# A first stage in two parts: norm, gates and rates of the first 512 tokens ahead of the others

## The chip, the cores and the metric

The kernel runs on one core of one Trainium2 chip. The metric is the device time of the program in microseconds (us), from its start to the last result written; of several executions the median is taken. A core has five engines with an instruction queue each, worked off in order: TensorE (PE in the profile), VectorE (DVE), ScalarE (ACT), GpSimd (POOL) and SyncE (SP), which here only issues transfers. They meet through semaphores.

## The reference

One layer on x of 2048 tokens and 512 features: a layer norm, a gated delta-rule attention with 16 value heads, and a mixture of two of eight feed-forward experts whose silu gates the attention's output.

```python
xn = _layernorm(x, axis=-1)
mixed = _causal_conv_silu(xn @ W_qkv, conv_w)        # q, k: 8 heads of 128; v: 16 of 128
z = xn @ W_z
beta = jax.nn.sigmoid(xn @ W_b)
g = -jnp.exp(A_log) * jax.nn.softplus(xn @ W_a + dt_bias)
# per token: S = S * exp(g); v_adj = (v - k @ S) * beta; S = S + k v_adj; o = q @ S
o = o * lax.rsqrt(mean(o * o) + EPS) * norm_weight * jax.nn.silu(z)
s = o @ W_out
router_logits = xn @ gate_w.T
_, sel = jax.lax.top_k(router_logits.sum(axis=0), TOP_K)   # two experts for all tokens
# out = sum over the two of softmax weight * (gelu(xn @ w1 + b1) @ w2 + b2)
x = x + s * silu(out)
```

## The kernel before, in words

Everything is in one program with an order written out by hand: one function for each engine lists its instructions, and each waits for counts of named semaphores. There is no planner; what stands first in a queue runs first, and what stands behind a waiting instruction waits with it.

*First stage.* x comes in eight parts of two tiles of 128 tokens (`x_in`). VectorE takes the statistics of a part (`stats_of`, L1122 to L1127), GpSimd raises the variance to the power -0.5 (L1481) and normalises the two tiles in place (L1484), TensorE turns each tile (`turn_x`, L304), ScalarE copies it to `xn_hi` (L736), and VectorE forms the remainder `xn_lo` (`low_part`, L1132); products are made of three terms of such high and low parts (L290 to L292). Four tiles, 512 tokens, make a block of tokens. Of each, a small projection of 40 columns (`small`) gives beta, the decay input and the router's logits; it is turned back (`turn_ab`, L321) and copied to `ab`. When all 2048 tokens are there, VectorE makes the gates of all at once (`gates`, L1143 to L1162), 256 columns wide: a softplus by a series of eleven steps, and beta. Sums of logits (L343) pick the experts (`router`). From the gates come the rates: sums over a chunk of 128 tokens by three matmuls (`gate_sums`), exponents on ScalarE, a turn (`turn_rates`, L337), and four stores to memory (`eg_dram`, `dec_dram`, L1796 and L1797), from where they come back spread over all partitions (E, L1643; `decb`).

*Attention.* 32 steps, one for each of 8 key heads and 4 token blocks, in a pipeline of four stages. Block b is: k and q projected and convolved (`convolve`, L1200); pair matrices of k with k and q (`pair_matrices`, L420); norms of the keys (`key_norms`, L1220 to L1231), a running product of the growth E (`scan`, L1204), and the products CP (`pairs`, L1241, semaphore CP counts four per block); the diagonal blocks of CP are stored (`store_blocks`: half on SyncE L1665, half on ScalarE L910), loaded again spread (`load_blocks`, L1672, `A_in`) and inverted on GpSimd in 31 rounds of two instructions (`eliminate`, L1528 and L1530). In the next step the inverse V is stored (`store_inverse`, on SyncE L1679 and ScalarE L917, in each queue behind the block store of the newer block) and loaded (`load_inverse`, L1688), joined to larger blocks on TensorE (`join_y32` and so on), and in the step after it the recurrence runs. Behind the attention comes the feed-forward, then the output.

*Around the change.* Before the steps start, VectorE has in its queue: all statistics and low parts, two convolutions of block 0, the gates, the router, k of block 1, the scans of block 0; then step 0 with key norms and pairs. GpSimd has all eight roots and sixteen normalises, then the weight splits of v (L1536), the clearing of VT and V64, the splits of z, and the steps. SyncE stores all rates, reads the numbers of the experts into registers (L1800) and then loads E.

## Time and profile before

| | us |
|---|---|
| median of 3 runs (lowest, highest) | 2161.2 (2160.35, 2166.19) |
| the profiled execution, its own time | 2165.89 |
| its span, first to last instruction | 2164.1 |
| TensorE busy | 2058.8 (95%) |
| VectorE, GpSimd, ScalarE busy | 1238.0, 966.1, 881.9 |

The span is from the first to the last instruction; the execution's time holds 1.8 us around it. The page cuts the span into 40 slices of 54 us and gives the busy share of each engine in tenths. The chain of waits follows the end of a stretch back to what released each step. The timeline lists instructions with start, duration and, in brackets, the idle time of the engine before them and what ended it. A group's "xN" rows merge N equal instructions.

### The profile page before, as it was taken

To read this page: it belongs to the slowest core of one execution; us is meant where nothing else is said; L and a number is where in the kernel's file an instruction comes from. 1 tells how busy PE (TensorE), PEld (TensorE's weight loads), DVE (VectorE), ACT (ScalarE), POOL (GpSimd) and SP (SyncE) were. 2 spreads that over 40 slices of the span, in tenths; PEclk is the share of its full clock that TensorE was granted. 3 is DMA by queue.
4 is the path that set the end of the run, shared out by engine and by line. 5 is a ranking of instruction groups with operands and counts; after the bars stand their busy time and mean duration, and the time that the engine had idled before them with its cause. 6 is when DMAs were issued, how large, how long until landed. Compare 5 with 4: busy or idle time off the path is not lost.

```text
span 2164.1 us, 39542 instructions
## 1 busy us (share of the span) xinstructions
PE 2058.8 (95%) x13994; PEld 1744.7 (81%) x13994; DVE 1238.0 (57%) x2875; ACT 881.9 (41%) x2476; POOL 966.1 (45%) x2295
## 2 busy tenths in 40 slices
PE   5479999999999999999999999999999999999999
PEld 3368888888888888888888878888888888887887
DVE  5657777777687777777776473333334433364221
ACT  2335555556465564555545432222223322232111
POOL 7276776768677776777776411001101121010001
PEclk9689999999999999999999999999999999999999
DMA  3234354434536344343434120000100111022331
GB/s 107 49 52 98 76 93 89 88 92 80 94 80 100 84 93 89 82 96 88 98 63 98 46 94 30 20 20 30 30 20 20 39 30 49 0 87 89 117 118 58
DMA packets 218996, 150.68 MB, mean 70 GB/s; under 512 B 113200, under 2 KB 200112, under 8 KB 216752
## 3 DMA queue, kind: packets, MB, share of 16 engines
q1 hardware_dynamic: 183984, 143.95, 27.9%
q10 hardware_dynamic: 34816, 4.20, 1.3%
q8 instruction: 112, 1.84, 0.4%
q14 instruction: 84, 0.69, 0.1%
HBM read 118.48 MB, written 29.62 MB: 68 GB/s over the span
## 4 chain that ended last, share of the span: by engine, by line
PE 56%; POOL 14%; issue 13%; DMA 8%; DVE 3%; SPq 3%; ACT 1%; ACTq 0%; POOLq 0%; DVEq 0%
PE bank L290 15%; PE bank L292 14%; PE bank L291 14%; POOL V L1530 4%; POOL prod L1528 4%; DMA VT<-v_dram 4%; PE bank L522 2%; PE bank L513 2%; DMA decb<-dec_dram 2%; PE bank L496 1%; PE bank L420 1%; PE bank L532 1%; PE bank L504 1%; POOL qd L1510 1%; POOL x_in L1484 1%
## 5 line engine op out<-in xcount | busy, mean ns | idle before, releaser
L1528 POOL TENSOR_TENSOR prod<-A_in,V 128x60 f32<-128x60 f32 (+24 forms) x992 | 295.6, 298 | 223.7 <-DMA A_in<-a_dram 158.3
L1530 POOL TENSOR_TENSOR V<-V,prod 128x60 f32<-128x60 f32 (+24 forms) x992 | 301.9, 304 | 77.7
L1584 POOL TENSOR_TENSOR ffn_w_lo<-ffn_raw,ffn_w_hi 128x1024 fp32r<-128x1024 f32 x32 | 76.7, 2398 | 497.3 <-ACT ffn_w_hi L1009 497.3
L1019 ACT ACTIVATE hid<-bank,bias 128x512 f32<-128x512 f32 x128 | 88.0, 687 | 467.2 <-PE bank L292 467.2
L1386 DVE TENSOR_TENSOR h_lo<-hid,h_hi 128x512 fp32r<-128x512 f32 x128 | 90.1, 707 | 314.3 <-ACT h_hi L1026 314.3
L1399 DVE SCALAR_TENSOR_TENSOR gate_acc<-bank,rw,gate_acc 128x512 f32<-128x512 f32 x256 | 190.4, 749 | 76.6 <-PE bank L292 69.9
L290 PE MATMUL bank<-ffn_w_hi,h_hi 128*128 128x512 f32 x512 | 202.7, 396 | 6.0 <-DVE gate_acc L1399 5.0
L290 PE MATMUL bank<-xn_hi,ffn_w_hi 128*128 128x512 f32 x512 | 202.1, 395 | 0.0
L292 PE MATMUL bank<-ffn_w_hi,h_lo 128*128 128x512 f32 x512 | 201.8, 394 | 0.0
L291 PE MATMUL bank<-ffn_w_lo,h_hi 128*128 128x512 f32 x512 | 201.8, 394 | 0.0
L292 PE MATMUL bank<-xn_hi,ffn_w_lo 128*128 128x512 f32 x512 | 201.1, 393 | 0.0
L291 PE MATMUL bank<-xn_lo,ffn_w_hi 128*128 128x512 f32 x512 | 200.6, 392 | 0.0
L1286 DVE SCALAR_TENSOR_TENSOR S<-S,total,bank 128x128 f32<-128x128 f32 x256 | 77.2, 342 | 165.9 <-PE bank L522 165.5
L290 PE MATMUL bank<-w_hi_z,xn_hi 128*128 128x256 f32 x512 | 156.9, 306 | 3.9 <-DVE cvx_v L1200 3.6
L292 PE MATMUL bank<-w_hi_z,xn_lo 128*128 128x256 f32 x512 | 146.1, 285 | 0.0
L291 PE MATMUL bank<-w_lo_z,xn_hi 128*128 128x256 f32 x512 | 146.0, 285 | 0.0
L1200 DVE SCALAR_TENSOR_TENSOR cvx_v<-bank,taps,cvx_v 128x512 f32<-128x512 f32 x192 | 142.8, 744 | 5.3 <-ACT cvx_v L800 0.8
L1204 DVE TENSOR_TENSOR_SCAN E<-E,cst 128x256 f32<-128x256 f32 x128 | 92.9, 766 | 57.3 <-DMA E<-eg_dram 57.3
L290 PEld LDWEIGHTS bank<-ffn_w_hi,h_hi 128*128 128x128 f32 x512 | 96.7, 189 | 28.9 <-issue 6.8
L292 PEld LDWEIGHTS bank<-ffn_w_hi,h_lo 128*128 128x128 f32 x512 | 96.6, 189 | 22.6
L291 PEld LDWEIGHTS bank<-ffn_w_lo,h_hi 128*128 128x128 f32 x512 | 96.8, 189 | 22.2
L292 PEld LDWEIGHTS bank<-xn_hi,ffn_w_lo 128*128 128x128 f32 x512 | 96.0, 188 | 22.0
(217 smaller groups left out, 5235.2 us busy)
## 6 DMA issues: line engine op xcount, KB each, us to landing
E<-eg_dram SPq DMA_DIRECT2D x64, 256.0 KB, 7.7
A_in<-a_dram SPq DMA_DIRECT2D x32, 512.0 KB, 3.9
decb<-dec_dram SPq DMA_DIRECT2D x128, 128.0 KB, 4.5
og_dram<-og SPq DMA_DIRECT2D x64, 256.0 KB, 2.2
ffn_raw<-w SPq DMA_DIRECT2D x32, 512.0 KB, 3.6
og_in<-og_dram SPq DMA_DIRECT2D x16, 1024.0 KB, 5.4
w_raw<-group_w SPq DMA_DIRECT2D x48, 256.0 KB, 7.7
x_in<-x SPq DMA_DIRECT2D x8, 512.0 KB, 7.0
```

The lines of the kernel that those rows point to most:

```text
L290: pe.matmul(ps, lh, rh, start=first, stop=False)
L291: pe.matmul(ps, lh, rl, start=False, stop=False)
L292: return pe.matmul(ps, ll, rh, start=False, stop=last)
L1019: act.activation(hid[:, i % 2, :], bank[i % 4][:, :], ACT.Gelu_apprx_tanh, bias=bias1[:, k, f * NF + ft:f * NF + ft + 1]).then_inc(S_["gel ...
L1200: dve.scalar_tensor_tensor(cv[:, at], P_BANK[kind][:, :], taps[:, 4 * gr + n, j:j + 1], cv[:, at], MUL, ADD).then_inc(S_[f"conv_{kind}"], 1)
L1204: dve.tensor_tensor_scan(E[:, c, :], E[:, c, :], C["ident2"], 0.0, MUL, ADD).then_inc(S_["E"], 1)
L1286: r = dve.scalar_tensor_tensor(S[:, h, :], S[:, h, :], total[:, cg, h0 + h:h0 + h + 1], bank[K_BANK][:, h * HD:(h + 1) * HD], MUL, ADD)
L1386: dve.tensor_tensor(h_lo[:, hb, ft, :], hid[:, i % 2, :], h_hi[:, hb, ft, :].bitcast(f32), SUB).then_inc(S_["h_lo"], 1)
L1399: dve.scalar_tensor_tensor(gate_acc[:, t, :], bank[4 + c][:, :], rw[:, k, t:t + 1], gate_acc[:, t, :], MUL, ADD).then_inc(S_["acc"], 1)
L1528: pool.tensor_tensor(prod[:, 0:m, 0:n], column, V[:, vb, 0:m, j:j + 1].to_broadcast([P, m, n]), MUL).then_inc(S_["product"], 1)
L1530: pool.tensor_tensor(V[:, vb, 0:m, j + 1:B32], V[:, vb, 0:m, j + 1:B32], prod[:, 0:m, 0:n], ADD).then_inc(S_["solve_step"], 1)
L1584: pool.tensor_tensor(fw[m, "lo", n % 2][:, :], raw[:, i % 2, :], fw[m, "hi", n % 2][:, :].bitcast(f32), SUB).then_inc(S_["ffn_lo"], 1)
```

## The change

The tokens of the first block get their norm, small projection, gates and rates as part 0 (`GATES = ((0, CPS), (CPS, NT))`); the other 1536 tokens are part 1. Step 0 of the attention is taken out of the loop and written into the first stage: pair matrices, key norms, scans, pairs, block store and 20 of 31 elimination rounds of block 0 stand ahead of the gates of part 1. The normalise moves from GpSimd to VectorE; GpSimd keeps the roots, the eighth behind the first four rounds of elimination. The sums of the logits are made on VectorE first (`score_parts`), one matmul instead of sixteen. The rates leave in two goes, two stores and then four; the numbers of the experts are read in step 30. `turn_x` goes round three banks instead of four, and some buffers lie elsewhere.

```diff
+GATES = ((0, CPS), (CPS, NT))
@@ tensor
+            def gate_sums(p):
+                pe.wait_ge(S_["softplus"], p + 1)
+                flat = g[:, :, :].rearrange("p t h -> p (t h)")[:, gate_cols(p)]
+                for n, name in enumerate(("upto", "after", "ones")):
+                    pe.matmul(gate_bank(p, n), C[name], flat, start=True, stop=True).then_inc(S_["sums"], 1)
...
             def join_y32(b):
...
+                else:
+                    pe.wait_ge(S_["exp_sum"], 6)
+                    pe.wait_ge(S_["rows"], 2)
+                    pe.wait_ge(S_["router"], 1)
...
-            for t in range(NT):
+            for t in range(CPS + 1):
                 turn_x(t)
...
+            pe.wait_ge(S_["sw_lo"], 1)
+            small(0)
+            turn_x(5)
+            turn_ab(0)
+            project_k(-1)
+            turn_x(6)
+            project_q(-1)
+            turn_x(7)
             pe.wait_ge(S_["constants1"], 16)
+            gate_sums(0)
+            turn_rates(0)
+            turn_x(8)
+            turn_x(9)
+            turn_q(0)
+            pair_matrices(-1, 0)
+            small(1)
+            turn_x(10)
+            turn_ab(1)
+            turn_x(11)
+            project_k(0)
+            pair_matrices(0, 1)
+            project_q(0)
+            for t in range(12, NT):
+                turn_x(t)
+            small(2)
+            turn_ab(2)
+            project_v0(0)
+            small(3)
+            turn_ab(3)
+            pair_matrices(0, 0)
+            gate_sums(1)
+            turn_rates(1)
             score_sums()
...
-            for st in range(NU + 1):
...
+            for st in range(1, NU + 1):
                 attention_step(st)
@@ vector
+            def normalise(t):
+                dve.wait_ge(S_["rstd"], t // TPX + 1)
+                dve.tensor_scalar(x_in[:, t, :], x_in[:, t, :], moments[:, t, 0:1], rstd[:, t:t + 1], SUB, MUL).then_inc(S_["xn"], 1)
...
+            stats_of(0)
+            stats_of(1)
+            normalise_part(0)
+            stats_of(2)
+            normalise_part(1)
+            low_parts(0)
+            normalise_part(2)
+            low_parts(1)
+            for n in range(2):
+                split_weights(n)
+            stats_of(3)
+            normalise_part(3)
+            low_parts(2)
             dve.wait_ge(S_["gate_in"], 48)
+            gate_start(0)
+            stats_of(4)
+            gate_series(0)
+            normalise_part(4)
+            low_parts(3)
             convolve(0, "k")
             convolve(0, "q")
-            gates()
+            stats_of(5)
+            normalise_part(5)
+            low_parts(4)
+            stats_of(6)
+            normalise_part(6)
+            low_parts(5)
...
+            key_norms(0, 0)
...
+            query_norms(0)
+            convolve(1, "k")
+            stats_of(7)
+            normalise_part(7)
+            low_parts(6)
+            convolve(1, "q")
+            low_parts(7)
+            convolve(0, "v0")
+            gate_start(1)
+            score_parts()
+            gate_series(1)
             router()
-            convolve(1, "k")
             for c in range(CPS):
-                scan(0, c)
+                scan(1, c)
@@ gpsimd
-                for t in range(q * TPX, (q + 1) * TPX):
-                    pool.tensor_scalar(x_in[:, t, :], x_in[:, t, :], moments[:, t, 0:1], rstd[:, t:t + 1], SUB, MUL).then_inc(S_["xn"], 1)
...
+            eliminate(0, 0, 4)
+            root(7)
+            eliminate(0, 4, 12)
+            lengths(0)
+            eliminate(0, 12, 20)
@@ sync
+            sp.wait_ge(S_["rows_zero"], 1)
+            store_rates(0, 0, CPS)
+            sp.wait_ge(S_["rows_out"], 32)
             load_growth(0, 0)
             load_growth(0, 1)
+            load_begin(0)
+            for n in range(4, len(PARTS)):
+                load_part(n)
+            store_blocks(0, (0, 1, 2, 3))
+            load_blocks(0)
+            sp.wait_ge(S_["rows_zero"], 2)
+            store_rates(0, CPS, 2 * CPS)
+            store_rates(2, 2 * CPS, NT)
+            sp.wait_ge(S_["rows_out"], 96)
+            load_growth(1, 0)
+            load_growth(1, 1)
```

VectorE's queue before, from the end of the router to the pairs of block 0 (CP is written by L1220 and L1241, E is the growth):

```order
L1200 SCALAR_TENSOR_TENSOR cvx_k<-bank,taps,cvx_k 128x512 x3
L1204 SCALAR_TENSOR_TENSOR E<-E,cst 128x256 x4
L1279 MEMSET S 128x256
L1220 SCALAR_TENSOR_TENSOR CP,norms<-bank,cst 128x128 x2
L1224 TENSOR_SCALAR norms<-norms 128x2
L1226 RECIPROCAL inv_n<-norms 128x2
L1228 TENSOR_TENSOR c_neg<-neg_beta,inv_n 128x4
L1231 TENSOR_TENSOR c_rem<-c_neg,remain 128x4
L1241 SCALAR_TENSOR_TENSOR CP<-bank,c_neg,E 128x2x128 x4
```

and in the changed kernel, what stands directly behind the last pairs and the query norm of block 0; L1171 to L1176 are the statistics of part 7, L1180 the normalise, L1185 the low parts, L1261 convolutions, L1198 the begin of the second gates:

```order
L1261 SCALAR_TENSOR_TENSOR cvx_k<-bank,taps,cvx_k 128x512 x3
L1171 BN_STATS stats<-x_in 128x6
L1173 BN_AGGR moments<-stats 128x2
L1171 BN_STATS stats<-x_in 128x6
L1173 BN_AGGR moments<-stats 128x2
L1176 TENSOR_SCALAR rstd<-moments 128x2
L1180 TENSOR_SCALAR x_in<-x_in,moments,rstd 128x512 x2
L1185 TENSOR_TENSOR xn_lo<-bank,xn_hi 128x4x128 x2
L1261 SCALAR_TENSOR_TENSOR cvx_q<-bank,taps,cvx_q 128x512 x3
L1185 TENSOR_TENSOR xn_lo<-bank,xn_hi 128x4x128 x2
L1261 SCALAR_TENSOR_TENSOR cvx_v<-bank,taps,cvx_v 128x512 x3
L1198 TENSOR_TENSOR tmp<-ab,dtb 128x192
```

The pairs of block 0 stand now ahead of the last two tiles' norm, the second gates and the router, which were all ahead of them.

GpSimd's queue before, from the last part's root (L1481) and normalise (L1484) to the first round of elimination (L1528, L1530):

```order
L1481 TENSOR_TENSOR rstd<-rstd,powers 128x2
L1484 TENSOR_SCALAR x_in<-x_in,moments,rstd 128x512 x2
L1536 TENSOR_TENSOR w_lo_v<-w_raw,w_hi_v 128x512 x2
L1488 MEMSET VT 128x2048
L1489 MEMSET V 128x512
L1536 TENSOR_TENSOR w_lo_z<-w_raw,w_hi_z 128x4x128 x2
L1528 TENSOR_TENSOR prod<-A_in,V 128x31
L1530 TENSOR_TENSOR V<-V,prod 128x31
```

and in the changed kernel, from root 6 (L1585) through the weight splits (L1637) to root 7 behind the fourth round:

```order
L1585 TENSOR_TENSOR rstd<-rstd,powers 128x2
L1637 TENSOR_TENSOR w_lo_v<-w_raw,w_hi_v 128x512 x2
L1637 TENSOR_TENSOR w_lo_z<-w_raw,w_hi_z 128x4x128 x2
L1629 TENSOR_TENSOR prod<-A_in,V 128x31
L1631 TENSOR_TENSOR V<-V,prod 128x31
L1629 TENSOR_TENSOR prod<-A_in,V 128x30
L1631 TENSOR_TENSOR V<-V,prod 128x30
L1629 TENSOR_TENSOR prod<-A_in,V 128x29
L1631 TENSOR_TENSOR V<-V,prod 128x29
L1629 TENSOR_TENSOR prod<-A_in,V 128x28
L1631 TENSOR_TENSOR V<-V,prod 128x28
L1585 TENSOR_TENSOR rstd<-rstd,powers 128x2
```

The normalises have left GpSimd, and the last root has moved behind four rounds of elimination, which wait for the load of `A_in`.

## Rows read from the trace of the kernel before

**Rows 1.** The page, busy tenths of TensorE in 40 slices.
```profile
PE   5479999999999999999999999999999999999999
```

**Rows 2.** Chain of waits, 0 to 165 us: start, duration, what.
```profile
65.06 0.43 PE bank L292
...
74.31 2.02 DMA dec_dram<-rows
...
98.07 1.70 DMA a_dram<-CP
99.79 3.92 DMA A_in<-a_dram
...
127.83 0.56 SPq L1679
...
132.49 10.06 DMA VT<-v_dram
```

**Rows 3.** Three lines by themselves: durations min/median/max in ns, first and last start.
```profile
L1484 POOL TENSOR_SCALAR x_in<-x_in,moments,rstd x16: 2072/2076/2080, 7.9 to 44.5; 128x512 f32<-128x512 f32 x16
...
L1377 DVE TENSOR_SCALAR gate_acc<-bias,rw x16: 476/478/2566, 1254.3 to 1293.5; 128x512 f32<-128x512 f32 x16
...
L1153 DVE SCALAR_TENSOR_TENSOR tmp<-tmp x8: 424/426/1443, 61.8 to 67.0; 128x256 f32<-128x256 f32 x8
```

**Rows 4.** Timeline of VectorE, 0 to 165 us: start, duration, line.
```profile
4.87 0.69 DVE L1122 BATCH_NORM_STATS2 stats<-x_in 128x6 f32<-128x512 f32 x1 [4.87 <-DMA x_in<-x]
...
30.92 0.68 DVE L1122 BATCH_NORM_STATS2 stats<-x_in 128x6 f32<-128x512 f32 x1
...
32.73 0.68 DVE L1132 TENSOR_TENSOR xn_lo<-bank,xn_hi 128x512 fp32r<-128x512 f32 x1
...
58.80 1.75 DVE L1148 RECIPROCAL tmp<-tmp 128x256 f32<-128x256 f32 x1
...
68.40 0.43 DVE L1156 SCALAR_TENSOR_TENSOR g<-tmp,arate 128x256 f32<-128x256 f32 x1
...
83.28 1.27 DVE L1204 TENSOR_TENSOR_SCAN E<-E,cst 128x256 f32<-128x256 f32 x2 [5.23 <-DMA E<-eg_dram]
86.00 1.27 DVE L1204 TENSOR_TENSOR_SCAN E<-E,cst 128x256 f32<-128x256 f32 x2 [1.45 <-DMA E<-eg_dram]
...
92.52 0.29 DVE L1220 SCALAR_TENSOR_TENSOR CP<-bank,cst 128x128 f32<-128x128 f32 x1 [2.23 <-PE bank L420]
...
93.74 1.66 DVE L1241 SCALAR_TENSOR_TENSOR CP<-bank,c_neg,E 128x256 f32<-128x256 f32 x4
95.31 2.32 DVE L1200 SCALAR_TENSOR_TENSOR cvx_q<-bank,taps,cvx_q 128x512 f32<-128x512 f32 x3
```

**Rows 5.** Timeline of GpSimd, the same stretch.
```profile
41.58 0.72 POOL L1481 TENSOR_TENSOR rstd<-rstd,powers 128x2 f32<-128x2 f32 x1
...
61.73 2.68 POOL L1536 TENSOR_TENSOR w_lo_v<-w_raw,w_hi_v 128x512 fp32r<-128x512 f32 x2 [15.19 <-ACT w_hi_v L785]
...
106.31 0.28 POOL L1528 TENSOR_TENSOR prod<-A_in,V 128x54 f32<-128x54 f32 x1
```

**Rows 6.** Timeline of SyncE, issues of transfers.
```profile
77.74 0.90 SPq L1643 DMA_DIRECT2D E<-eg_dram  x2
...
95.43 0.82 SPq L1665 DMA_DIRECT2D a_dram<-CP  x2
```

**Rows 7.** Timeline of TensorE, the same stretch.
```profile
10.15 1.09 PE L304 MATMUL bank<-cst,x_in 128*128 128x128 f32 x4 [10.15 <-POOL x_in L1484]
...
41.28 0.48 PE L290 MATMUL bank<-xn_hi,w_hi_q 128*128 128x512 f32 x1
...
44.16 0.60 PE L304 MATMUL bank<-cst,x_in 128*128 128x128 f32 x4
...
53.96 0.43 PE L321 MATMUL bank<-cst,ab_T 40*128 40x40 f32 x4 [0.67 <-ACT ab_T L742]
```

**Rows 8.** Timeline of ScalarE, a table load.
```profile
63.80 1.28 ACT L764 ACT_TABLE_LOAD   x1
```

More of the change, by code:

```diff
@@ L152, in build @@
         p1 = ExitStack()
-        cst1 = alloc(p1, "cst1", [given - kept])
-        C.update({n: cst1[:, a - kept:b - kept] for n, (a, b) in where.items() if kept <= a < given})
         x_in = alloc(p1, "x_in", [NT, D])
@@ L322, in turn_ab @@
                 i.then_inc(S_["ab_turned"], 1)
-            def gate_sums():
-                pe.wait_ge(S_["softplus"], 1)
-                flat = g[:, :, :].rearrange("p t h -> p (t h)")
-                pe.matmul(bank[6][:, 0:NT * HEADS], C["upto"], flat, start=True, stop=True).then_inc(S_["sums"], 1)
-                pe.matmul(bank[3][:, 0:NT * HEADS], C["after"], flat, start=True, stop=True).then_inc(S_["sums"], 1)
-                pe.matmul(bank[4][:, 0:NT * HEADS], C["ones"], flat, start=True, stop=True).then_inc(S_["sums"], 1)
@@ L334, in turn_rates @@
                 for n, src in enumerate((eg, decay)):
                     flat = src[:, :, :].rearrange("p t h -> p (t h)")
-                    for half in range(2):
-                        i = pe.transpose(bank[5][:, (2 * n + half) * P:(2 * n + half + 1) * P], flat[:, half * P:(half + 1) * P], C["ident"])
+                    part = flat[:, CPS * HEADS * p:CPS * HEADS * (p + 1)]
+                    i = pe.transpose(bank[6][0:CPS * HEADS, n * P:(n + 1) * P], part, C["ident"])
+                    if p:
+                        i = pe.transpose(bank[6][:, (2 + n) * P:(3 + n) * P], flat[:, P:2 * P], C["ident"])
@@ L539, in attention_step @@
                     chain_keys(st - 2, 0)
-                if now and st:
+                if now:
                     turn_q(st)
@@ new lines, in gate_sum, with rates @@
+            def gate_sum(p, n):
+                dst = (decay, remain, total)[n][:, :, :].rearrange("p t h -> p (t h)")
+                act.wait_ge(S_["sums"], 3 * p + n + 1 if p else 3)
+                act.activation(dst[:, gate_cols(p)], gate_bank(p, n), ACT.Exp).then_inc(S_["exp_sum"], 1)
+            def rates(p):
+                r = slice(*GATES[p])
+                low = slice(0, CPS * HEADS)
+                act.wait_ge(S_["softplus"], p + 1)
+                act.activation(eg[:, r, :], g[:, r, :], ACT.Exp).then_inc(S_["exp_steps"], 1)
+                gate_sum(p, 0)
+                act.wait_ge(S_["rows_turned"], p + 1)
+                if p:
+                    act.wait_ge(S_["rows_out"], 32)
+                    act.copy(rows[:, 2:4, :], bank[6][:, 256:512].rearrange("p (a t) -> p a t", a=2))
+                act.copy(rows[low, 0:2, :], bank[6][low, 0:256].rearrange("p (a t) -> p a t", a=2)).then_inc(S_["rows"], 1)
+                act.wait_ge(S_["rows"], p + 1)
+                if p:
+                    act.copy(rows[:, 2, 0:1], C["zero"][:, 0:1])
+                act.copy(rows[low, 0, 0:1], C["zero"][low, 0:1]).then_inc(S_["rows_zero"], 1)
+                gate_sum(p, 1)
+                gate_sum(p, 2)
@@ L924, in attention_step @@
                     put_z64(st - 2)
-                if now and st:
+                if now:
                     squares_q(st)
@@ new lines, in low_part, with gate_step, gate_start @@
+                dve.tensor_tensor(xn_lo[:, :, dst], turn_bank(t)[:, :].rearrange("p (k c) -> p k c", k=ND), xn_hi[:, :, dst].bitcast(f32), SUB).then_inc(S_["xn_lo"], 1)
+            steps = 0
+            def gate_step(i):
+                nonlocal steps
+                steps += 1
+                i.then_inc(S_["softplus_steps"], 1)
+                dve.wait_ge(S_["softplus_steps"], steps)
+            def gate_start(p):
+                r = slice(*GATES[p])
+                dve.wait_ge(S_["ab_in"], (1, NSB)[p])
+                dve.tensor_tensor(y[:, r, :], a_[:, r, :], bc_heads(dtb, r.stop - r.start), ADD).then_inc(S_["beta"], 1)
+                dve.wait_ge(S_["beta"], 4 * p + 1)
+                gate_step(dve.tensor_scalar(g[:, r, :], y[:, r, :], 0.0, None, ALU.max))
@@ new lines, in vector @@
+            scan(0, 1)
+            pairs(0, 0)
+            pairs(0, 1)
+            key_norms(0, 1)
+            scan(0, 2)
+            scan(0, 3)
+            pairs(0, 2)
+            pairs(0, 3)
+            query_norms(0)
[9 more added lines that the diff above has]
+            gate_series(1)
@@ L1476, in gpsimd, with root @@
         def gpsimd(pool):
-            def normalise(q):
+            def root(q):
                 r = slice(q * TPX, (q + 1) * TPX)
@@ L1743, in attention_step @@
                     sp.wait_ge(S_["proj_q"], NU)
+                    sp.wait_ge(S_["router"], 1)
+                    index.extend(sp.value_load(expert[0:1, k:k + 1], min_val=0, max_val=EXPERTS - 1) for k in range(TOP))
                     load_ffn(0, 1, index)
```

299 lines of the change are left out of this document (142 added, 157 removed).

## The prediction

> **What bounds the kernel now.** I read the busy slices first: TensorE is at nine tenths or more from the fourth slice to the end, only the first three (some 160 us) have gaps [rows 1]. A change of the first stage can therefore win only what it takes off the time until TensorE fills, and it wins that once, as a shift of all that follows. The chain of waits of that stretch says what TensorE waits for [rows 2]. Step 0 stores the blocks of its pair matrices (landing from 98.07), loads them back (99.79 to 103.71), GpSimd eliminates, and at 127.83 the inverse is stored; the last of four loads of it lands at 142.55, joins follow, and TensorE is full from there on. So the point that counts is the store of block 0's inverse at 127.83: it and what is queued behind it on SyncE and ScalarE (load of block 1, growth of block 2, the loads of the inverse, silu of v1) move together. In the kernel before it waits for the elimination. SyncE and ScalarE issue it behind the block store of step 1, so in the changed kernel it needs both: V of block 0, and CP of block 1 (all eight of its pair products). I walk both.
>
> **The pace of the normalise step.** GpSimd takes 2.07 us a tile; a TENSOR_SCALAR of VectorE of the same 128x512 size with one tensor and a per-partition scalar takes 0.48 us [rows 3], 0.40 from start to start. Two pointer scalars in one instruction are not in the trace; bounds are 0.40 and the 2.07 of GpSimd, and I take 0.40, the same form and engine.
>
> **CP of block 0, by VectorE's queue.** It is nearly always busy up to there, so its instructions add up [rows 4]. First x at 4.87. Seven parts of statistics at 1.81 (30.92 to 32.73): 12.7. Fourteen tiles at 0.40: 5.6. Twelve low parts and two weight splits at 0.60 (0.68 less the overlap): 8.4. Gates of 512 tokens, 64 columns wide: eleven scalar-tensor steps (0.29 at 128 columns, 0.43 at 256, so 0.22, plus 0.04 between), two reciprocals (1.75 at 256, some 0.55 here) and eight short ones: 6.0. Two convolutions at 2.25: 4.5. Three times the normalise follows its own statistics directly and waits for GpSimd's root, 0.72 [rows 5] and two hand-overs: 2.9. Two halves of key norms (92.52 to 93.74, 1.22), two scans (1.25) and pairs (1.6): 8.1, and between them the trip to TensorE, 2.23. Waits for x and for ScalarE's copies, an estimate: 1.0. Sum 56.2. The first gates' growth rates are no bound: softplus is ready at some 29, and with the path of the fifth stretch below (15.5) E is in by 45, while VectorE comes to its scan at 49. Removed here are the gates of all 2048 tokens, the router and a convolution in front of the pairs, and the score sums on TensorE.
>
> To this the shared-access terms are added. Two of the eight L1153 took 1.44 instead of 0.43 us [rows 3], just while GpSimd ran the two weight splits of L1536 (61.73 to 64.41) [rows 5]: a VectorE instruction with two tensors in SBUF waited out a GpSimd one of 1.3 us. In the changed kernel GpSimd has these splits right behind root 6, where VectorE normalises tiles 12 and 13. That a TENSOR_SCALAR waits likewise is shown nowhere; bounds 0 and 2 x 1.02, and I take 2.0, since the neighbour is the same instruction: CP of block 0 at 58.2, against 95.4 before.
>
> **From there to root 7.** All four block stores are now SyncE's: three issues at 0.41 [rows 6], then 1.70 to land; the load back and four rounds of elimination 6.52 (99.79 to 106.31) [rows 2, 5]; then the root of part 7, which stands behind them, 0.8. Together 10.3: 68.5. This is the wait that the order adds: VectorE has its statistics of part 7 some 4.5 us after CP and stands about 6 us at normalise of tiles 14 and 15, with low parts 12 to 15, a convolution of q, one of v0 and all gates of the other 1536 tokens behind it.
>
> **From root 7 to the second gates.** Normalise 0.5, eight transposes 1.9 (1.09 for four, less the overlap); the small projection of tokens 1024 to 1535; its copy and turn 1.1 (0.67 and 0.43); v0 of block 0; the last small projection; copy, turn and copy 1.5 [rows 7]. Twelve matmuls of 512 columns take 2.88 (41.28 to 44.16) or, where TensorE stood before, 12 x 0.43 = 5.1 [rows 2, 7]. The first group comes after a gap of some 10 us: 4.0, between the two; the next two 2.88. That is 14.8; tiles 14 and 15 meet the elimination on GpSimd, 0.28 a product: 0.5. At 83.8 the second gates begin.
>
> **The second gates.** Add, absolute value, a table load of 1.28 [rows 8] and exponent: 2.45. The series at 192 columns: eleven steps at 0.40, a reciprocal of 1.35, five at 0.29: 7.2. Elimination of block 0 still runs on GpSimd for its first half; each of the two-tensor steps may wait for one of 0.3, so 0 to 3.5, and I take 1.5, since only part of them meet. Softplus at 95.0.
>
> **Rates out and back.** From softplus (end 68.83) to the last rate store landed (76.33) it was 7.5 [rows 2, 4]; 0.25 less as pair matrices no longer stand in between. The read of the expert numbers that filled 76.33 to 77.74 is gone to step 30. Load of the growth to the second scan, 77.74 to 86.00: 8.26 [rows 4, 6]. Together 15.5: 110.5.
>
> **CP of block 1.** Two scans, clearing S, key norms, pairs, TensorE, key norms, pairs: 1.27 + 0.2 + 1.22 + 1.6 + 2.23 + 1.22 + 1.6 = 9.3, so 119.8. The elimination of block 0 has ended long before (68.5 and some 21 us of the remaining rounds), so the store of the inverse now waits for CP of block 1 and two issues, 0.9: 120.7 against 127.83. **The shift is 7.1 us.** The profiled execution would go from 2165.89 to 2158.8; it lies 4.7 above the median of 2161.2, so the runs should show 2154.1. Hidden: the router and its choice of experts (behind rates and growth of block 1, 15 us), the other statistics and roots, weight splits of v and z on GpSimd (between root 6 and the landing of A), the x tiles' bank now one of three (their low parts are done two tiles earlier), the added waits of join_y32 on router, rows and sums (past by then). Moved SyncE work, growth 0, V's start and two weight loads, is issued before CP of block 0.
>
> The Trainium skill, "SBUF — State Buffer", section "Who interferes with whom", says that a VectorE instruction with two SBUF inputs, or in a mode that uses both port pairs as tensor_scalar can, contends with a GpSimd instruction that reads SBUF, and the second to start blocks for the other's whole length. The 1.44 of L1153 agrees for two inputs; no run here shows it for tensor_scalar. By it tiles 12 and 13 would lose the 2.0 taken above, and without it the shift would be 9.1.
>
> **Rivals.**
> - The shared-access terms (2.0, 0.5, 1.5) don't come: shift 11.1, 2150.1. For it: the normalises may start first, and six of eight L1153 ran at 0.43. Against: two did not.
> - TensorE stays slow through the three groups behind root 7: 15.4 instead of 9.8, shift 1.5, 2159.7. For it: the twelve of block 1's k took 0.43 each throughout [rows 2]. Against: those of q at 41.28 did not.
> - Slower: VectorE's normalise with two pointer scalars runs at a price near GpSimd's. All sixteen tiles lie on the path: at 2.07 each 16 x 1.67 = 26.7, 2180.8. It eats the gain at 0.84 us a tile, and costs 0.3% of the time beyond 1.25. For it: no such form in the trace; against: L1377 at 0.48.
> - The change does not reach the end: what TensorE fills up with is ready no earlier, because the loads of the inverse take 10.06 [rows 2] among others and bunch worse: 2161. Against: they are issued in the same order behind the same stores.
>
> **How the numbers follow.** Forecast 0.50 (own range 2150 to 2158), no shared-access loss 0.20, slow TensorE 0.18, slow normalise 0.07, no effect 0.05. Within 0.3% (6.5 us, about what can be told from no change) lie a good third of the forecast's own cases, 0.19, with the third and the fifth: 0.42. Faster 0.31 + 0.20 = 0.51. Slower 0.07. The sum rests on some sixty hand-overs, so I let the range go from 2147 (no losses, shorter waits) to 2163.
>
> **What would show it.** Normalise of VectorE at 0.48; CP of block 0 done near 58; GpSimd's eighth root after four rounds, near 68, with VectorE idle about 6 us before tile 14; a normalise of 12 or 13 over 1.3; second softplus near 95; CP of block 1 near 120 with the first rounds idle on GpSimd between 90 and the next load; the inverse stored right behind. Wrong would be: the store still waiting for the elimination, CP of block 0 above 65, or growth of block 1 not the last thing that block 1's pairs wait for.

## The result, and the profile after

| | before | changed |
|---|---|---|
| median, us (lowest, highest; 20 runs each) | 2164.16 (2153.43, 2175.17) | 2155.13 (2148.94, 2163.59) |
| ratio, 95% interval | | 0.9961 (0.9949 to 0.9973) |
| the same, timed again | | 0.9960 (0.9947 to 0.9973) |
| profiled execution, its span | 2165.89, 2164.1 | 2154.04, 2152.0 |

The change makes the kernel faster by 8.4 us (5.8 to 11.0), by the ratio; the prediction was 7.1 us and 2154.1. That the absolute time also came within 1 us is partly chance: the prediction took 7.1 from 2161.2, the median of three runs before, and over twenty runs that median is 2164.16. Of TensorE's busy tenths the first three slices still have the gaps, as before [rows 1], with one 8 in the middle, and the chain of waits still goes through the load of block 0's inverse [rows 2], which now lands at 135.82 (125.72 and 10.10) instead of 142.55:

```profile
PE   5479999999999999999999899999999999999999
```

```profile
61.97 1.69 DMA a_dram<-CP
63.67 3.83 DMA A_in<-a_dram
71.42 2.08 PE bank L316 x8
...
102.95 7.54 DMA E<-eg_dram
...
120.34 2.13 DMA a_dram<-CP
125.72 10.10 DMA VT<-v_dram
```

What has gone from this chain is GpSimd's elimination: before, it filled the chain from 104 to 128; now the second gates' rates, growth and pairs fill it. Of GpSimd only roots are left in it.

The timeline of VectorE (start, duration, line, in brackets the idle time before and what ended it) answers [rows 4]: the normalise of tiles 10 to 15 (L1180), the last of block 0's products CP (L1302), whose end is called the growth columns of block 0 below, the second gates (L1198 to L1217), growth and pairs of block 1.

```profile
39.51 2.91 DVE L1180 TENSOR_SCALAR x_in<-x_in,moments,rstd 128x512 f32<-128x512 f32 x2 [0.81 <-POOL rstd L1585]
...
46.25 2.91 DVE L1180 TENSOR_SCALAR x_in<-x_in,moments,rstd 128x512 f32<-128x512 f32 x2 [0.82 <-POOL rstd L1585]
...
58.94 1.63 DVE L1302 SCALAR_TENSOR_TENSOR CP<-bank,c_neg,E 128x256 f32<-128x256 f32 x4
...
70.73 1.00 DVE L1180 TENSOR_SCALAR x_in<-x_in,moments,rstd 128x512 f32<-128x512 f32 x2 [6.04 <-POOL rstd L1585]
...
85.16 0.50 DVE L1198 TENSOR_TENSOR tmp<-ab,dtb 128x192 f32<-128x192 f32 x1 [1.17 <-ACT ab L772]
...
89.50 0.36 DVE L1210 TENSOR_TENSOR tmp<-tmp 128x192 f32<-128x192 f32 x1
89.89 0.36 DVE L1211 TENSOR_TENSOR tmp<-tmp 128x192 f32<-128x192 f32 x1
90.29 0.26 DVE L1212 TENSOR_SCALAR tmp<-tmp 128x192 f32<-128x192 f32 x1
90.58 3.11 DVE L1214 SCALAR_TENSOR_TENSOR tmp<-tmp 128x192 f32<-128x192 f32 x8
...
94.51 0.36 DVE L1217 SCALAR_TENSOR_TENSOR g<-tmp,arate 128x192 f32<-128x192 f32 x1
...
110.51 1.27 DVE L1265 TENSOR_TENSOR_SCAN E<-E,cst 128x256 f32<-128x256 f32 x2 [1.41 <-DMA E<-eg_dram]
...
118.25 1.65 DVE L1302 SCALAR_TENSOR_TENSOR CP<-bank,c_neg,E 128x256 f32<-128x256 f32 x4
```

GpSimd in the same stretch [rows 5]: the fill of VT, v's weight splits, root 7, a step of the elimination beside the second gates.

```profile
39.43 1.81 POOL L1589 MEMSET VT<- 128x2048 f32 x1
...
46.19 2.69 POOL L1637 TENSOR_TENSOR w_lo_v<-w_raw,w_hi_v 128x512 fp32r<-128x512 f32 x2
...
69.99 0.71 POOL L1585 TENSOR_TENSOR rstd<-rstd,powers 128x2 f32<-128x2 f32 x1
...
90.03 0.32 POOL L1631 TENSOR_TENSOR V<-V,prod 128x24 f32<-128x24 f32 x1
```

SyncE [rows 6]: the loads of growth, the block store of step 1, and behind it the store of block 0's inverse, the point on which the prediction rests.

```profile
102.54 0.89 SPq L1752 DMA_DIRECT2D E<-eg_dram  x2
...
119.93 0.82 SPq L1774 DMA_DIRECT2D a_dram<-CP  x2
120.80 1.23 SPq L1788 DMA_DIRECT2D v_dram<-V  x2
```

The store has moved from 127.83 to 120.80, by 7.0 us. The two pairs at 39.51 and 46.25 take 2.91 us where the pair at 70.73 takes 1.00: each has one of GpSimd's rows beside it. All sixteen normalises by themselves (durations min/median/max in ns):

```profile
L1180 DVE TENSOR_SCALAR x_in<-x_in,moments,rstd x16: 529/544/2459, 8.7 to 71.2; 128x512 f32<-128x512 f32 x16
```

### The profile page after: what moved, and what is told of

Read it like the earlier page. It is cut to its first block, busy times and chain, and to the rows that moved or that the text cites. A ratio compares the mean times of both kernels' runs of the same rounds, so it can differ in the third digit from the quotient of the medians.

```text
span 2152.0 us, 39542 instructions
## 1 busy us (share of the span) xinstructions
PE 2043.9 (95%) x13972; PEld 1732.3 (80%) x13972; DVE 1249.5 (58%) x2913; ACT 886.4 (41%) x2489; POOL 935.5 (43%) x2279
## 3 DMA queue, kind: packets, MB, share of 16 engines
q10 hardware_dynamic: 34272, 4.14, 1.3%
## 4 chain that ended last, share of the span: by engine, by line
PE 53%; POOL 14%; issue 14%; DMA 9%; DVE 5%; SPq 4%; ACT 1%; ACTq 1%; POOLq 0%; DVEq 0%
PE bank L303 14%; PE bank L305 14%; PE bank L304 14%; DMA VT<-v_dram 5%; POOL V L1631 5%; POOL prod L1629 4%; PE bank L531 1%; PE bank L540 1%; POOL qd L1611 1%; PE bank L514 1%; PE bank L434 1%; SPq L1797 1%; DMA A_in<-a_dram 1%; DMA decb<-dec_dram 1%; PE bank L550 1%
## 5 line engine op out<-in xcount | busy, mean ns | idle before, releaser
L1261 DVE SCALAR_TENSOR_TENSOR cvx_v<-bank,taps,cvx_v 128x512 f32<-128x512 f32 x192 | 142.9, 744 | 9.5 <-ACT cvx_v L835 5.0
```

The source lines that it names most:

```text
L1261: dve.scalar_tensor_tensor(cv[:, at], P_BANK[kind][:, :], taps[:, 4 * gr + n, j:j + 1], cv[:, at], MUL, ADD).then_inc(S_[f"conv_{kind}"], 1)
```

## Experiments

Theory: the time follows the store of block 0's inverse one to one. What sets the store is a chain through VectorE's normalise of tiles 10 to 13, the growth columns of block 0, root 7, the second gates and the pairs of block 1; the elimination of block 0, which set it before, has slack. Rivals: the move of the normalise alone, or the new order alone, makes the gain; or the elimination is still on the way. The runs were made in several goes, in which the kernel before had medians of 2152.8 to 2156.3; so versions are compared by their ratio to it, and not by absolute times.

**The changed kernel again.** No edit, for comparison with the versions that have one part undone or a cost added.

> The changed kernel as it is, timed again beside the others of this call, so that the kernels with one part undone or one cost added stand against it and not only against the kernel before. Theory: its profile repeats its landmarks to 0.5 us (growth columns of block 0 at 60.5, tile 14 at 70.7, second gates 85.2, store of the inverse 120.8), and its time is again 0.9961 of the kernel before, with 0.9949 to 0.9973 as the interval so far.

Ratio 0.9960, store at 121.07, tile 14 at 70.81. The landmarks of the first stage repeat to 0.5 us; farthest off are the second gates (85.65 for 85.16).

**Root 7 ahead of the elimination.**

> The changed kernel with one edit: GpSimd issues root 7 behind the last weight split and ahead of the whole elimination of block 0, instead of behind its fourth column. In the changed kernel VectorE stands 6.04 us ahead of the normalise of tile 14 (70.73), because root 7 (69.99, 0.71) is queued behind the wait for A_in (63.67 + 3.83) and four columns. Theory (the last two tiles' norm starts the chain that ends in the store of block 0's inverse, 120.80): the root ends about 65.4, right behind the second of its statistics (64.52 + 0.17), tile 14 is normalised at about 65.5, 5.2 us earlier, the second gates start near 80, the store comes near 115.6 and the whole takes about 2149.9 against 2155.1 of the changed kernel (about 0.9937 of the kernel before). Rival A (the elimination, whose start is unchanged and which runs to 91.8, or the projections of TensorE behind it set the second gates): tile 14 is early but the second gates stay at 85.2 and the time at 2155. Rival B (steps in the first attention steps take the gain): the store moves 5 us and the end less than 2.

```diff
-            eliminate(0, 0, 4)
             root(7)
-            eliminate(0, 4, 12)
+            eliminate(0, 0, 12)
```

VectorE, then SyncE:

```profile
65.40 1.00 DVE L1180 TENSOR_SCALAR x_in<-x_in,moments,rstd 128x512 f32<-128x512 f32 x2 [0.81 <-POOL rstd L1585]
```

```profile
116.13 1.24 SPq L1787 DMA_DIRECT2D v_dram<-V  x2
```

Tile 14 comes 5.3 us earlier, the store 4.7; the ratio is 0.9935 (0.9914 to 0.9956), near the 0.9937 expected. The wait that the prediction named (VectorE some 6 us ahead of tile 14) is on the path.

**GpSimd's fills and v's splits out of the way.**

> The changed kernel with one edit: GpSimd clears VT and V64 ahead of root 5, and splits v's weights ahead of root 6, so that neither runs while VectorE normalises tiles 10 to 13. In the changed kernel each of these two pairs takes 2.91 us (from 39.51 and 46.25) where a pair elsewhere takes 1.00; beside the first stands the fill of VT (39.43, 1.81), beside the second the split of v's weights (46.19, 2.69 for two). Theory (VectorE's normalise stands while GpSimd fills or subtracts, and VectorE's row sets the growth columns of block 0): both pairs take 1.0, the last growth column of block 0 (60.5) comes 3.0 to 3.8 earlier, everything behind it too, store of the inverse near 117, time about 2151.3 (0.9944 of the kernel before). Rival A (VectorE would wait for ScalarE's high parts or TensorE's turned tiles instead): the pairs fall to 1.0 but the growth columns come under 1 us earlier and the time stays within 1 us of 2155. Rival B (the pairs' 2.91 us has another cause than the two neighbours): they stay near 2.9 at a new place.

```diff
-            for q in range(6):
+            for q in range(5):
                 root(q)
             clear_inverse()
-            root(6)
+            root(5)
             for n in range(2, 4):
                 split_weights(n)
+            root(6)
```

VectorE, then SyncE:

```profile
39.99 1.00 DVE L1180 TENSOR_SCALAR x_in<-x_in,moments,rstd 128x512 f32<-128x512 f32 x2 [0.81 <-POOL rstd L1585]
...
44.82 1.00 DVE L1180 TENSOR_SCALAR x_in<-x_in,moments,rstd 128x512 f32<-128x512 f32 x2 [0.81 <-POOL rstd L1585]
```

```profile
117.05 1.24 SPq L1789 DMA_DIRECT2D v_dram<-V  x2
```

Both pairs fall to 1.00 and the store comes 3.75 us earlier: the neighbours were the cause, and each cost 1.9 us. The ratio is 0.9953; its interval (0.9935 to 0.9972) holds both the 0.9944 expected and the 0.9961 of the changed kernel, so here the store shows the effect and the time does not.

**Both edits.** First and second time:

> Both edits together: GpSimd's fills ahead of root 5, v's splits ahead of root 6, root 7 ahead of the elimination. Theory: the two add, because the first moves the growth columns of block 0 and the second takes root 7 off the way from them: tile 14 is normalised near 61.7 (70.73 in the changed kernel), the last growth column of block 1 (119.9) comes near 111, the store of the inverse (120.8) near 111.7, and the time is about 2146 (0.992 of the kernel before). Rival: the second gates are then set by TensorE's projections of the second half or by the elimination, which share neither edit: store near 115, time near 2150, as with the better of the two alone.

> The version with both edits (GpSimd's fills ahead of root 5, v's splits ahead of root 6, root 7 ahead of the elimination) timed again, since its first interval, 0.9886 to 0.9939, rests on 6 runs. Theory: its store of block 0's inverse comes again within 0.5 us of 112.3, 8.5 ahead of the changed kernel, and as the time follows the store, the ratio to the kernel before is 0.992 (0.996 less 8.5 of 2156). Rival (steps behind the first stage take part of it back): the store repeats, the ratio is 0.994 or more.

They add: tile 14 at 61.22, the store at 112.34 and, again, 111.22. The ratios are 0.9913 (0.9886 to 0.9939) and 0.9933 (0.9917 to 0.9949). The first interval lies wholly below those of the changed kernel (from 0.9949 and 0.9947), the second meets their lower ends. This version is faster than the kernel before by 14 to 19 us; that it is also faster than the changed kernel is shown by the first interval and, 8.5 and 9.6 us, at the store.

**A delay ahead of the second gates' series.**

> The changed kernel with about 30 small fills added on VectorE ahead of the second gates' series (87.77), each waiting for the one before; they write a buffer that is written again before it is read. By the nearest row, fills of 0.1 us on GpSimd and VectorE's smallest operations of 0.16 to 0.2, they take 4 to 6 us together; the profile gives the true sum D. Theory (a one-time shift: what delays the second gates delays all that follows, because TensorE is full from the first attention step on): the store of the inverse moves from 120.8 by D, and the time grows by D, to about 2160. Rival A (slack behind it, in the first attention step or in the feed-forward stage, takes it up): the store moves by D and the time by less than D/3. Rival B (the second gates aren't on the way to the store): the store stays at 120.8.

```diff
-                so, n = S_["router_steps"], 0
+                so, n = S_["router_steps"], 30
...
             score_parts()
+            for n in range(30):
+                dve.memset(pick[:, :, :], 0.0).then_inc(S_["router_steps"], 1)
+                dve.wait_ge(S_["router_steps"], n + 1)
             gate_series(1)
```

```profile
86.55 4.18 DVE L1543 MEMSET pick<- 128x16 f32 x30
90.76 0.29 DVE L1208 TENSOR_SCALAR tmp<-tmp 128x192 f32<-128x192 f32 x1
```

The first edit only moves the router's count of steps past the added ones. D, the sum of the fills, is 4.18 us, but L1208 no longer waits for ScalarE (1.38 us in the changed kernel, behind the table load), so 2.8 are left, and the store moves by 2.3 to 2.6, to 123.40. "By D" was wrong by that cover, which should have been taken off first. The ratio is 0.9977 (0.9960 to 0.9993), some 3.5 us above the changed kernel, with intervals that overlap: the store shows that the second gates are on the way, the time only agrees with it.

**Work on GpSimd inside the elimination.**

> The changed kernel with work added on GpSimd: after the twelfth column of block 0's elimination one fill and 20 additions over the whole buffer of products, which is written again before it is read. By the rows of GpSimd's other operations (0.32 for 76 elements, 0.75 for 256, 1.29 for 512) one addition takes 0.8 to 1.0 us, all about 18; the profile gives the sum. In the changed kernel the elimination ends at 91.8 and GpSimd then stands 34.88 us until 126.7. Theory (the elimination has slack, and VectorE's two-input steps of the second gates are not slowed by GpSimd beside them): the elimination ends near 110, the eight steps keep 3.1 us together (0.39 each), the store of the inverse stays at 120.8 and the time within 1 us of the changed kernel. Rival A (shared access, as the prediction had it with 1.5 us): GpSimd's wider operations run through the whole series, which grows by 1.5 to 3 us, and the store and the time by as much. Rival B (the elimination is on the way to the store): the time grows by 10 us and more.

```diff
             lengths(0)
+            pool.wait_ge(S_["solve_step"], 12)
+            pool.memset(prod[:, :, :], 0.0).then_inc(S_["half_pow"], 1)
+            for n in range(20):
+                pool.wait_ge(S_["half_pow"], n + 3)
+                pool.tensor_tensor(prod[:, :, :], prod[:, :, :], prod[:, :, :], ADD).then_inc(S_["half_pow"], 1)
+            pool.wait_ge(S_["half_pow"], 23)
             eliminate(0, 12, 20)
```

GpSimd, VectorE, SyncE:

```profile
77.17 13.75 POOL L1718 TENSOR_TENSOR prod<-prod 128x256 f32<-128x256 f32 x20
```

```profile
89.01 0.75 DVE L1210 TENSOR_TENSOR tmp<-tmp 128x192 f32<-128x192 f32 x1
89.79 0.66 DVE L1211 TENSOR_TENSOR tmp<-tmp 128x192 f32<-128x192 f32 x1
90.48 0.56 DVE L1212 TENSOR_SCALAR tmp<-tmp 128x192 f32<-128x192 f32 x1
91.08 3.25 DVE L1214 SCALAR_TENSOR_TENSOR tmp<-tmp 128x192 f32<-128x192 f32 x8
```

```profile
121.34 1.23 SPq L1794 DMA_DIRECT2D v_dram<-V  x2
```

One half of the theory holds: the elimination ends at 105.0 instead of 91.8, and the store stays (121.34), so it has slack. The other half fell. Beside GpSimd's additions of 256 elements VectorE's 0.36 became 0.75 and 0.66, and its 0.26 became 0.56; from the second gates to softplus (84.39 to 95.53) it took 11.1 us instead of 9.7. Of these 1.4 the store shows 0.5, because in this run the second gates had begun 0.8 earlier. In the changed kernel, beside the elimination's operations of 0.2 to 0.3 us, the same rows show 0.36, 0.36 and 0.26, as with GpSimd idle (L1217 at 94.51). The loss exists and depends on what GpSimd runs; which property of its operation decides (length, elements, operands) wasn't separated. The ratio, 0.9969 (0.9953 to 0.9985), can't be told from that of the changed kernel.

**One part alone: the normalise on VectorE in the old order.**

> The kernel before with one part of the change alone: the normalise of all 16 tiles is moved from GpSimd to VectorE, each part's behind the statistics of the part after it; the order is otherwise the old one, gates of all tokens at once. Theory (it is the move of the norm off GpSimd, 2.07 us a tile against 0.5, that brings the gates forward): GpSimd's row ends no longer at 46.5; tile 15 is normalised near 40, its low part (49.59 before) near 44, the gates (57.06 before) begin 5 to 7 us earlier, the store of block 0's inverse (127.83) as much, and the time falls by 5 to 7 us, to 0.997 of the kernel before: most of what the whole change brought. Rival (ScalarE's high parts, TensorE's turns and the convolutions between them pace the first stage, and only the new order in two parts brings the gain): the last low part moves less than 3 us, the time less than 2.

```diff
+                if 0 <= q - 1 < XPARTS:
+                    dve.wait_ge(S_["rstd"], q)
+                    for t in range((q - 1) * TPX, q * TPX):
+                        dve.tensor_scalar(x_in[:, t, :], x_in[:, t, :], moments[:, t, 0:1], rstd[:, t:t + 1], SUB, MUL).then_inc(S_["xn"], 1)
...
-                for t in range(q * TPX, (q + 1) * TPX):
-                    pool.tensor_scalar(x_in[:, t, :], x_in[:, t, :], moments[:, t, 0:1], rstd[:, t:t + 1], SUB, MUL).then_inc(S_["xn"], 1)
```

VectorE, GpSimd, SyncE:

```profile
51.36 0.42 DVE L1143 TENSOR_TENSOR tmp<-ab,dtb 128x256 f32<-128x256 f32 x1
```

```profile
121.36 0.22 POOL L1531 TENSOR_TENSOR V<-V,prod 128x8 f32<-128x8 f32 x1
```

```profile
121.60 1.21 SPq L1680 DMA_DIRECT2D v_dram<-V  x2
```

The gates begin at 51.36 (57.06 before), the elimination ends at 121.6 and the store starts at 121.60, 6.2 us earlier. The ratio is 0.9977 (0.9965 to 0.9990). The move alone brings the store nearly as far as the whole change, with the elimination still last.

**The other part alone: the new order with the normalise on GpSimd.**

> The changed kernel with that one part undone: its order in two parts stays, but GpSimd normalises all 16 tiles, each pair behind its root, as in the kernel before. By its rows a pair then takes 4.14 us on GpSimd behind a root of 0.72: tile 3 is done at 17.7 instead of 12.9, so the first gates come 4 to 5 us later (22.7 to about 27). VectorE loses 8.5 us of normalise and of waits for the roots between the first gates and the growth columns of block 0, so these come at about 58 instead of 60.5; root 7 then ends about 68.2, and tiles 14 and 15, 4.1 us on GpSimd, at 72.4 instead of 71.7. Theory (in the new order the place of the normalise is worth nothing, because the two gates' lateness is paid back on VectorE's row): store of the inverse within 1.5 us of 120.8 and time within 2 us of the changed kernel. Rival A (the 4 to 5 us of the first gates go through to the growth columns): store near 125 and time 4 to 5 us above the changed kernel, half of the change's gain lost. Rival B (most of the gain was the move): time back at the kernel before.

GpSimd takes the tiles of a part directly behind its root; `normalise` on VectorE is empty. VectorE, GpSimd, SyncE:

```profile
91.38 0.36 DVE L1197 TENSOR_TENSOR tmp<-ab,dtb 128x192 f32<-128x192 f32 x1 [1.17 <-ACT ab L772]
```

```profile
43.92 0.72 POOL L1584 TENSOR_TENSOR rstd<-rstd,powers 128x2 f32<-128x2 f32 x1 [8.43 <-DVE rstd L1176]
44.74 4.14 POOL L1587 TENSOR_SCALAR x_in<-x_in,moments,rstd 128x512 f32<-128x512 f32 x2
...
72.67 4.14 POOL L1587 TENSOR_SCALAR x_in<-x_in,moments,rstd 128x512 f32<-128x512 f32 x2
```

```profile
126.48 1.23 SPq L1790 DMA_DIRECT2D v_dram<-V  x2
```

The theory fell, and the path of rival A holds only in part. The first gates come 5.0 us later (27.93 for 22.96). The statistics of part 5 stand behind them in VectorE's queue (41.94 for 36.80), GpSimd waits 8.43 us for these, and only then normalises for 4.14. But VectorE pays back three of the five: the growth columns of block 0 end at 62.5 instead of 60.5, 2 us later. The larger part comes behind them, which neither the theory nor a rival had: tiles 14 and 15 take 4.14 us on GpSimd instead of 1.00, and TensorE, which now stands another 0.97 us between the turns of these two tiles, has a granted clock of 0.50 (1.2 GHz) until past 82 us, so that its first group of projections takes 5.0 us instead of 3.3. So the second gates begin at 91.38 instead of 85.16. The store comes at 126.48, as near to the kernel before as to rival A's 125; the ratio is 0.9980 (0.9964 to 0.9996). The new order needs the fast normalise; alone it brings 1.4 us at the store.

**Going on from the version with both edits: statistics in a gap.**

> That version with one thing more: VectorE takes the statistics of tiles 14 and 15 into its wait of 1.95 us for TensorE ahead of the second key norms of block 0 (50.3 to 52.2 in the version with both edits), GpSimd's root 7 comes ahead of z's weight splits, and VectorE normalises tiles 14 and 15 right behind the last growth column of block 0 (56.2) and ahead of the key convolution. By its rows: statistics 1.9 us, so the wait shrinks to nothing and the growth columns stay near 56.3; tile 14 is normalised near 56.3 instead of 61.2, that is 2.3 for the convolution, 1.9 for the statistics and 0.8 for the root earlier, 4.9 in all; the convolution's 2.3 us now stand behind it, ahead of the low parts, beside TensorE's turns and ScalarE's high parts. Theory (the norm of the last two tiles is what the second gates wait for): second gates near 72.5 instead of 77.4, store of the inverse near 107.4 instead of 112.3, ratio to the kernel before 0.9895. Rival (with the norm gone, ScalarE's weight casts and high parts, from 56.6 to 59.3 and 66.2, or TensorE's projections of the second half set the gates): store 110 or later, ratio 0.991 or more.

VectorE, GpSimd, TensorE:

```profile
56.57 2.62 DVE L1180 TENSOR_SCALAR x_in<-x_in,moments,rstd 128x512 f32<-128x512 f32 x2
```

```profile
56.24 2.67 POOL L1637 TENSOR_TENSOR w_lo_z<-w_raw,w_hi_z 128x512 fp32r<-128x512 f32 x2 [2.75 <-ACT w_hi_z L820]
```

```profile
62.15 1.11 PE L316 MATMUL bank<-cst,x_in 128*128 128x128 f32 x4 [3.59 <-DVE xn_lo L1185]
```

Tile 14 is normalised 4 to 5 us earlier, and nothing follows: TensorE's turn of tile 15 waits for the low part that now stands behind the key convolution, and the splits of z's weights meet the pair (2.62). Behind that wait of 3.59 TensorE's granted clock is 0.50 from 63 to 66 us, and eight of the next twelve matmuls take 0.43 instead of 0.23. Store 111.17, ratio 0.9914 (0.9895 to 0.9934).

**Low parts ahead of the convolution, splits behind the normalise.**

> The version with the statistics in the gap, with two more moves: VectorE takes the low parts of tiles 12 and 13 ahead of the key convolution, directly behind the normalise of tiles 14 and 15, and GpSimd's splits of z's weights wait until all 16 tiles are normalised. In the version before it the second gates did not move (76.33 against 76.19 without the early statistics): VectorE normalised tile 14 at 56.57, but TensorE's turn of tile 15 stood 3.59 us to 62.15 for the low part behind the convolution (59.19 to 61.4), and the pair took 2.62 us with the splits (56.24, 2.67) beside it. Theory (this queue order alone held the gain back): the pair takes 1.0, the low parts of 12 and 13 come at 57.7 instead of 61.4, the turn of tile 15 near 58.5, TensorE's projections of the small weights near 59.5 instead of 62.9, second gates near 73, store of the inverse near 108 instead of 111.2, ratio to the kernel before 0.990. Rival (the convolutions of the second block, now later, hold TensorE's or ScalarE's next steps): second gates at 75.5 or later, store above 110.5, ratio as before, 0.9914.

ScalarE, then TensorE:

```profile
64.28 0.63 ACT L852 ACTIVATE kqT<-cvx_q 128x512 f32<-128x512 f32 x1 [1.60 <-DVE cvx_q L1261]
64.82 1.05 ACT L762 CAST xn_hi<-bank 128x512 fp32r<-128x512 f32 x2
65.76 0.58 ACT L768 COPY ab_T<-bank 40x512 f32<-40x512 f32 x1
```

```profile
66.39 0.44 PE L336 MATMUL bank<-cst,ab_T 40*128 40x40 f32 x4 [4.30 <-ACT ab_T L768]
```

The rival was right: TensorE's small projection starts at 59.08 as expected, and then it waits 4.30 us for the copy of its result, which stands in ScalarE's queue behind the activations of block 1's convolutions. Behind this wait, too, the granted clock is 0.50 for a while (67.5 to 70 us). Second gates 76.05, store 110.84, ratio 0.9933 (0.9912 to 0.9954). Against the version with both edits neither run shows a gain in the time; a next attempt would have to move ScalarE's copy ahead, which wasn't tried.

**All runs beside each other.** The gain in time is 2156 us, about the median of the kernel before beside these runs, times one less the ratio, with its interval:

| run | store of the inverse earlier by | time shorter by |
|---|---|---|
| new order, GpSimd normalises | 1.4 | 4.3 (0.9 to 7.8) |
| delay of 4.18 added | 4.4 | 5.0 (1.5 to 8.6) |
| normalise alone | 6.2 | 5.0 (2.2 to 7.5) |
| GpSimd's work added | 6.5 | 6.7 (3.2 to 10.1) |
| changed kernel, again | 6.8 | 8.6 (5.8 to 11.4) |
| changed kernel | 7.0 | 8.4 (5.8 to 11.0) |
| fills and splits away | 10.8 | 10.1 (6.0 to 14.0) |
| root 7 first | 11.7 | 14.0 (9.5 to 18.5) |
| both edits | 15.5 | 18.8 (13.2 to 24.6) |
| both edits, again | 16.6 | 14.4 (11.0 to 17.9) |
| statistics in the gap | 16.7 | 18.5 (14.2 to 22.6) |
| low parts first | 17.0 | 14.4 (9.9 to 19.0) |

Each interval holds its store's shift. That one profiled landmark at 120 us foretells the time of 2150 is what the prediction claimed with its "one-time shift". The intervals are 5 to 11 us wide, so one-to-one is borne out roughly: a line through the twelve rows, weighted by the intervals, has a slope of 1.02 when drawn through zero and of 0.86 (0.65 to 1.07) with a free offset.

## Why the prediction was right, and where it was not

- **A one-time shift of the store, 7.1.** Measured 7.0, and in the table above it agrees for twelve runs, as far as their intervals tell.
- **What the shift is made of.** The prediction summed the new order and the moved normalise together. In the old order the normalise alone brings 6.2, with the elimination still last; the new order alone brings 1.4. So most of the 7.0 did not need the two parts. What the order adds is that the elimination is off the path, and from there the two edits on GpSimd brought 8.5 more. Whether they would have paid in the old order was not run.
- **Normalise at 0.40 from start to start.** The pair takes 1.00 and the second starts 0.46 after the first; one takes 0.54. Six hundredths a tile too little, 0.8 for the fourteen tiles ahead of the growth columns of block 0.
- **CP of block 0, its growth columns, at 58.2.** They ended at 60.5. The 2.0 for tiles 12 and 13 was right (2.91 less 1.00). What failed is the list of who meets whom: tiles 10 and 11 lose the same 1.9 to the fill of VT, which the order puts behind root 5, and the prediction did not have it. With the 0.8 of the normalise that is 2.7; the other terms gave 0.4 back.
- **From there to root 7, 10.3.** Measured 10.2 (60.5 to 70.70), with the wait of 6.04 ahead of tile 14.
- **Root 7 to the second gates, 15.3.** Measured 14.5. The 0.5 for tiles 14 and 15 did not come: the pair at 70.73 took 1.00 beside the elimination. The rest is the first of the three groups of twelve matmuls, 3.3 instead of 4.0, less small losses elsewhere.
- **Second gates, 11.2.** Measured 9.7 (85.16 to 94.87). The term of 1.5 for shared access with the elimination did not come: of the steps the first lost 0.14 (0.50 at 85.16, where it takes 0.36 with root 7 first) and L1208 lost 0.05, the others kept their length. With heavier work on GpSimd it did come, 1.4.
- **Rates out and back 15.5, pairs of block 1 9.3.** Measured 15.6 and 9.4.

So it is luck that the total came out at 120.80 against 120.7; errors cancelled: 2.3 too few up to the growth columns, and 0.8 and 1.5 too many behind them. The shared-access terms, 4.0 in all, were 3.8 in all, but in other places. The rival without them (2150.1) is refuted by the fills-and-splits run, the slow TensorE by its own rows (the three groups took 3.3 and, the two behind, 5.8 together, 9.1 instead of 15.4), the slow normalise by the 0.54, and the one without effect by the ratio, whose interval ends below 1. What the slow TensorE feared does happen in other orders: with the normalise on GpSimd the first group took 5.0 us, at a granted clock of 0.50.

The rule drawn on (the Trainium skill, "SBUF — State Buffer", section "Who interferes with whom") said that tensor_scalar in a mode with both port pairs contends with GpSimd. The trace now agrees: 1.9 us lost beside a split that reads SBUF (46.19) and as much beside a fill that only writes (39.43), the longest single normalise taking 2.46. The limit to GpSimd instructions that read stands in that section for two SBUF inputs only; the prediction had put it on tensor_scalar too, and under it the fill does not count.

For two SBUF inputs beside a reading GpSimd instruction the trace agrees in the run with added work (0.36 to 0.75). Beside the elimination the loss is small and falls on GpSimd as well: VectorE's rows at 89.50 and 89.89 keep 0.36, though each started while a GpSimd step ran, and GpSimd's steps of 128x24 and 128x8 beside the series take 0.32 (90.03), 0.30 and 0.32 (91.11 and 91.48), where the kernel before had 0.24, 0.21 and 0.22. That the second to start waits for the whole length of the other is not what these rows show; there the measurement decides.

## To carry to other kernels

Where one engine is full from some point on, find the transfer whose landing lets it start, and predict that landmark: here its shift was the gain, within the intervals. When an instruction moves to an engine that shares access with another, write down for each of its new places what the other engine runs just then, fills included; moving two such neighbours was worth 3.75 us at the store here, and with root 7 moved as well 8.5, more than the 7.0 of the whole change. When a change has two parts, run each alone: here the one that the title does not name, the move of the normalise, alone brings 6.2 where both together bring 7.0. A gap that seems free has to be followed through the queues of all engines: two further moves were swallowed by the next engine's order.

## What the runs showed of the hardware

Two executions of the same changed kernel, the first profile and the one of the repeat, were 0.3 us apart at the store of the inverse, 7 us apart at 151 us and 0.8 us apart at the end. Windows of 4 us (for TensorE, its weight loads, VectorE, ScalarE and GpSimd the busy time and count; then the granted clock of TensorE, the share of the DMA engines and GB/s), first execution and then second:

```profile
138.00:142.00 4.00, 3.84 (x74) 3.21 (x75) 2.96 (x5) 2.95 (x8) 3.29 (x10) 1.00 0.13 39
142.00:146.00 4.00, 4.00 (x39) 3.51 (x38) 3.32 (x15) 1.44 (x5) 3.37 (x11) 1.00 0.02 4
```

```profile
138.00:142.00 4.00, 4.00 (x67) 3.65 (x63) 2.78 (x4) 1.99 (x5) 3.38 (x10) 0.50 0.14 40
142.00:146.00 4.00, 4.00 (x23) 3.05 (x21) 0.29 (x1) 1.14 (x4) 3.37 (x11) 0.50 0.02 4
```

Both had stood ahead of the diagonal of block 0 (2.87 and 2.18 us, waiting for VectorE's V). The first then ran at 2.4 GHz, the second at 1.2 until 154. The second did not make this up by being faster; the first was slowed later. The lag fell from 7.3 us at 537 to 4.8 at 575 and from 4.8 at 958 to 0.7 at 1013; in windows of 5 us the first execution has a granted clock of 0.74 and 0.92 from 550 to 560 and of 0.88 and 0.78 from 965 to 975, while the second has 1.00 throughout both stretches. By an estimate from these windows the clock makes up 1.7 us of each of these two steps. Why one execution is slowed at one place and not the other is left open. So two single profiles of this kernel may differ by 7 us in mid-course for no reason of the code; only the medians, and landmarks ahead of such a stretch, compare kernels.
